# Graph layer with experts: turns of 68 edge tiles in place of 87, with two row-fetched tiles each and four sum banks

**Trace summary.** The page is one execution under the profiler, slowest core; times in us unless marked ns, Lnnn a source line. Parts: engine busy times, 40 slices in busy tenths (PEclk is TensorE's granted clock), DMA queues, the critical chain, the costliest instruction groups (busy, mean ns, idle before and its releaser), DMA issues. The chain is left out here.

```text
span 7289.9 us, 123813 instructions
## 1 busy us (share of the span) xinstructions
PE 4117.3 (56%) x20247; PEld 3581.0 (49%) x20248; DVE 3206.0 (44%) x9381; ACT 1046.4 (14%) x2189; POOL 3840.7 (53%) x3854
## 2 busy tenths in 40 slices
PE   6454455555454456655555554554555567477777
PEld 5344444444444445444444444444444456366666
DVE  6343334343333335533333333333334676455554
ACT  3000000000000003300000000000000566344444
POOL 2555555555555552655555555555555056355555
PEclk9666666666666667766666667666666755799999
DMA  5222222222222221222222222222222044333333
GB/s 154 85 81 79 75 82 80 80 81 80 78 81 78 77 82 34 92 80 77 81 79 79 79 78 78 82 79 79 78 82 80 21 101 102 90 55 55 55 55 52
DMA packets 349144, 564.21 MB, mean 77 GB/s; under 512 B 120274, under 2 KB 241490, under 8 KB 348275
## 3 DMA queue, kind: packets, MB, share of 16 engines
q0 software_dynamic: 192656, 455.65, 23.6%
q1 hardware_dynamic: 128706, 85.77, 4.4%
q10 hardware_dynamic: 27168, 17.60, 0.8%
HBM read 479.28 MB, written 79.41 MB: 77 GB/s over the span
## 5 line engine op out<-in xcount | busy, mean ns | idle before, releaser
L745 POOL DMA_INDIRECT c_messages<-h,c_indices x3060 | 2896.0, 946 | 2348.1 <-PE c_partial L767 1130.4
L767 PE MATMUL c_partial<-c_onehot,c_messages 128*128 128x128 f32 x12240 | 2651.6, 391 | 2264.6 <-DVE c_onehot L776 1720.9
L767 PEld LDWEIGHTS c_partial<-c_onehot,c_messages 128*128 128x128 f32 x12240 | 2357.5, 287 | 2554.9 <-DVE c_onehot L776 1829.6
L795 DVE TENSOR_TENSOR sums<-sums,c_partial 128x256 f32 x3132 | 1312.6, 419 | 3223.5 <-remote 1841.0
L776 DVE TENSOR_SCALAR c_onehot<-iota,edge_dst,edge_w 128x128 f32<-128x128 f32 x3138 | 1119.1, 357 | 16.1 <-PEq L100 13.1
L711 ACT ACTIVATE c_indices<-edge_src 128x87 int32 (+1 forms) x36 | 9.7, 275 | 4878.5 <-issue 3588.7
L1681 POOL DMA_INDIRECT out<-ffn_result,ffn_table x204 | 323.1, 1584 | 385.8 <-DMA out<-ffn_result,ffn_table 328.0
L1662 POOL DMA_INDIRECT ffn_rows<-tokens,ffn_table x209 | 234.4, 1121 | 73.1 <-issue 64.0
L1728 PE MATMUL ffn_ps<-ffn_w_high,ffn_hT_high 128*128 x816 | 246.9, 303 | 0.0
L1347 POOL DMA_INDIRECT table<-rt_entry,rt_slot x196 | 201.8, 1029 | 82.1 <-issue 53.3
L767 PE MATMUL c_partial<-c_onehot,c_by_row 128*128 128x128 f32 x288 | 77.4, 418 | 293.2 <-DMA c_by_row<-h 233.6
(11 more groups left out here) (173 smaller groups left out, 4363.7 us busy)
## 6 DMA issues: line engine op xcount, KB each, us to landing
c_by_row<-h SPq DMA_DIRECT2D x4608, 1.0 KB
c_by_row<-h ACTq DMA_DIRECT2D x4608, 1.0 KB
c_messages<-h,c_indices POOLq DMA_INDIRECT x3060
pi_x<-in_x SPq DMA_DIRECT2D x14, 896.0 KB
h<-pi_h ACTq DMA_DIRECT2D x14, 896.0 KB
rt_x<-in_x SPq DMA_DIRECT2D x14, 896.0 KB
out<-rt_x SPq DMA_DIRECT2D x14, 896.0 KB
tokens<-rt_tokens SPq DMA_DIRECT2D x14, 896.0 KB
```

The source lines that it names most:

```text
L745: pool.indirect_dma_start(messages[:, ring_of[p], :], None, source, bass.IndirectOffsetOnAxis(ap=indices[:, u, p:p + 1], axis=0)).then_inc ...
L767: last = pe.matmul(partial[:, p % TURN_BANKS, g * P:(g + 1) * P], rows[:, g * P:(g + 1) * P], onehot[:, p % TURN_BANKS, :], start=True, st ...
L795: dve.tensor_tensor(where, where, partial[:, p % TURN_BANKS, 0:C].rearrange("p (g n) -> p g n", g=CG), ALU.add).then_inc(s_added, 1)
```

**Old kernel.**

| | before |
|---|---|
| median of 3 runs | 7286.79 us (7282.3 to 7316.95) |
| the profiled execution, time / span | 7291.64 us / 7289.9 us |
| PE busy | 4117.3 us (56%) |
| VectorE busy | 3206.0 us (44%) |
| GpSimd busy | 3840.7 us (53%) |
| gathers (L745) | 3060, 946 ns each, 2896.0 us busy, 2348.1 us idle before them |
| row DMAs (L689) | 4608 from SyncE's queue, 4608 from ScalarE's |
| mean granted TensorE clock | 0.712 of full speed |

**Reference program.**

```python
edge_index = jnp.stack([src, dst])                      # 200000 edges, sorted by dst, 12500 nodes, C = 256
x = x + gnn(_layernorm(x), edge_index, edge_weight, ...)
x = x + ffn(_layernorm(x))                              # 8 experts, each node goes to 2

def _hconv(x, src, dst, ew, w1, b1, w2, b2, g, b):      # runs twice in gnn
    h = jax.nn.relu(x @ w1 + b1)
    msg = ew[:, None] * h[src]
    agg = jax.ops.segment_sum(msg, dst, num_segments=x.shape[0])
    h = agg @ w2 + b2
    return jax.nn.relu(_bn(h, g, b))
```

**Patch.** A turn has 68 tiles in place of 87, so there are 23 turns in place of 18 for each layer (1564 steps in place of 1566). The two tiles fetched row by row are now 58 and 67. The ring of gathered messages has 22 buffers in place of 17 and GpSimd waits every 6 gathers in place of every 5; PSUM banks, one-hot buffers and the node registers are four in place of three. As the number of turns is odd, the loops that are unrolled by two get one turn behind them. All else is as it was.

```diff
--- before.py
+++ after.py
@@ -45,15 +45,15 @@
 assert EDGE_ROWS % RING == 0 and EDGE_ROWS >= STEPS and RING % SUM_BANKS == 0 and RING % LEAD == 0
 STEP_ROOM = EDGE_ROWS + LEAD
 
-TURN = 87
-BY_ROW = (70, 86)
-TURN_RING = 17
-TURN_BANKS = 3
-TURN_CHECK = 5
+TURN = 68
+BY_ROW = (58, 67)
+TURN_RING = 22
+TURN_BANKS = 4
+TURN_CHECK = 6
 TURNS = -(-EDGE_TILES // TURN)
 ROW_SEMS = 4
 ROW_BATCH = 16
-assert TURNS % 2 == 0 and TURN % TURN_BANKS == 0 and (TURN - len(BY_ROW)) % TURN_RING == 0
+assert TURNS % 2 == 1 and TURN % TURN_BANKS == 0 and (TURN - len(BY_ROW)) % TURN_RING == 0
 MORE_FIRST = TURNS * TURN
 MORE_SUMS = -(-(STEPS - MORE_FIRST) // RING)
 assert MORE_FIRST + MORE_SUMS * RING <= EDGE_ROWS
@@ -726,25 +726,30 @@
             with act.Fori(0, TURNS // 2 - 1) as r:
                 for u in range(2):
                     turn_of(r * 2 + u, u)
+            turn_of(TURNS - 3, 0)
             act.wait_ge(s_multiplied, (TURNS - 1) * TURN + BY_ROW[0] + 1)
             fetch_rows(act, regs, 0, TURNS - 1)
 
         @block.gpsimd
         def _(pool):
 
+            def gather_turn(i, u):
+
+                gate(pool, s_index, i + 1, passed)
+                for n, p in enumerate(gathered):
+                    if n % TURN_CHECK == 0:
+
+                        last = n + TURN_CHECK - 1 - TURN_RING
+                        before = gathered[last] + TURN if last >= 0 else gathered[last]
+                        gate(pool, s_multiplied, i * TURN + (before + 1), passed)
+                    pool.indirect_dma_start(messages[:, ring_of[p], :], None, source,
+                                            bass.IndirectOffsetOnAxis(ap=indices[:, u, p:p + 1], axis=0)
+                                            ).then_inc(s_message[ring_of[p]], 16)
+
             with pool.Fori(0, TURNS // 2) as r:
                 for u in range(2):
-                    i = r * 2 + u
-                    gate(pool, s_index, i + 1, passed)
-                    for n, p in enumerate(gathered):
-                        if n % TURN_CHECK == 0:
-
-                            last = n + TURN_CHECK - 1 - TURN_RING
-                            before = gathered[last] + TURN if last >= 0 else gathered[last]
-                            gate(pool, s_multiplied, i * TURN + (before + 1), passed)
-                        pool.indirect_dma_start(messages[:, ring_of[p], :], None, source,
-                                                bass.IndirectOffsetOnAxis(ap=indices[:, u, p:p + 1], axis=0)
-                                                ).then_inc(s_message[ring_of[p]], 16)
+                    gather_turn(r * 2 + u, u)
+            gather_turn(TURNS - 1, 0)
 
         @block.tensor
         def _(pe):
@@ -779,15 +784,15 @@
             dve.sem_inc(s_added, TURN_BANKS)
             for k in range(TURN_BANKS):
                 build(k, k).then_inc(s_onehot, 1)
-            regs = [dve.alloc_register(f"{name}_node{k}") for k in range(3)]
+            regs = [dve.alloc_register(f"{name}_node{k}") for k in range(4)]
             with dve.Fori(0, TURNS) as i:
                 for p in range(TURN):
                     n = i * TURN + p
-                    if p % 3 == 0:
-
-                        dve.load(regs, t["step_nodes"][0:1, bass.ds(n, 3)])
+                    if p % 4 == 0:
+
+                        dve.load(regs, t["step_nodes"][0:1, bass.ds(n, 4)])
                         nodes = [dve.snap(r, min_val=0, max_val=NODES_PAD - 1) for r in regs]
-                    where = sums[:, :, bass.ds(nodes[p % 3], P)]
+                    where = sums[:, :, bass.ds(nodes[p % 4], P)]
 
                     dve.wait_ge(s_multiplied, TURN + n + 1)
```

**Estimate beforehand.** SyncE's row-by-row fetch was taken to pace each turn: 61 + 58 = 119 us, turn about 126 us. 23 turns, 2898 us against 2583, add 315 us per sum, about 630 in all: 7920 us, range 7500 to 8350 us.

**Effect.** Change in run time: +11.6%.

The changed kernel takes 8134.04 us (median of 10 runs, 8112.45 to 8148.53) against 7292.45 us for the kernel before on the same chips. The ratio is 1.116, with a 95% interval of 1.1135 to 1.1184: slower by about 840 us. The profiled execution has a span of 8148.1 us against 7289.9 us, 858 us more.

What follows compares the result with a forecast made beforehand.

Steps and rivals of the forecast that it cites:

- SyncE's row fetch paces the turn: In the two message sums, SyncE's queue fetching its last tile row by row, without slack, sets 143.5 us a turn before.
- a fetch has a fixed part and a part that follows the gathers: SyncE's 128 rows: 61 us alone plus 0.94 us for each of 62 gathers, 119 us; turn about 126 us.
- The kernel before was priced too low: Baseline of each message sum in the kernel before: 18 turns of 143.5 us, 2583 us.
- the saved gathers, the ring of 22 and the fourth bank are worth nothing here: In the message sums, 24 gathers saved, deeper message ring and fourth bank gain nothing while SyncE's queue paces.
- 66 gathers need only 94 us: GpSimd's gathers in a turn: even at 1.4 us each, 66 need only 94 us, below the row fetch.
- The strongest way to the other side: SyncE's rows at 0.79 us with bunched gathers: 108 us a turn, 2484 us a sum, about 7090 us; chance of faster 0.09.

**Why the prediction was right, and where its size was off.**

The prediction was 7920 us, 630 us more than the kernel before, with a range of 7500 to 8350 us; measured were 8134 us, 842 us more.

The main cause: the time of the two message sums is the number of turns times what SyncE's queue needs for one turn, the 128 DMAs of its row-fetched tile and some 7 us between two fetches, and there are 23 turns in place of 18 for each sum. A turn went from 145.4 to 133.2 us only (means over the first sum without its first and last turn), though it holds 68 tiles in place of 87. With both row fetches left out after the first turn of each sum the kernel took 6787 us in place of 8134, and with the turn alone set to 112 tiles, 7053 us.

- **That SyncE's row fetch paces the turn** was right. From one fetch to the next the queue now issues rows for 126.3 us and needs 7.2 us for the rest. TensorE's wait for row-fetched tiles went from 234 to 1315 us, and GpSimd stands 27.6 us in a turn with its ring full. With SyncE's fetch left out the kernel took 7402 us (on a chip on which the kernel before was 0.9% faster), with ScalarE's left out 7958 us: the first of the two is the pacing one.
- **That a fetch has a fixed part and a part that follows the gathers** was right, and its sizes are the term that was off. The prediction took 61 us for 128 rows alone, 62 gathers in the fetch at 0.94 us each, and 6.6 us for the rest: 126 us a turn. With the gathers left out 128 rows took 63.4 us, 2.4 us more. In the changed kernel 64 and 65 gathers fall in two fetches of 125.8 us in the mean, by the windows below, and cost (125.8 - 63.4) / 64.5 = 0.97 us each, 62.4 us in place of 58. The rest is 7.2 us, 0.6 us more. Together 133 us in place of 126. The two sums took 3059 and 3048 us where 2898 were predicted for each, 311 us too few for both. The cost of a gather is no constant: in the kernel before 83 fell in a fetch of 136.9 us (the prediction took 81), which with 63.4 us for the rows is 0.89 us each. Why it rose to 0.97 is open.
- **The kernel before was priced too low** as well: 18 turns of 143.5 us are 2583 us, but its sums took 2623 and 2621 us. In the first, the first turn took 169 us, the 16 behind it 145.4 us each, and the last 127. That takes 78 us off again: 630 + 311 - 78 = 863 us, by which the spans of the two profiled executions differ within 5 us. By the medians it is 842 us. That the two errors partly cancel is luck.
- **That the saved gathers, the ring of 22 and the fourth bank are worth nothing here** was right in effect, as turns and fetch account for the whole difference; no run put one of the three back alone. That 66 gathers need only 94 us was not: with both row fetches left out a turn took 102.2 us, 1.55 us a gather. There is less room under the row fetch than GpSimd's issue of a gather every 1.25 us suggests.
- **The strongest way to the other side**, by which the kernel would have become faster (7090 us), had rows at 0.79 us each, 108 us for a turn. Gathers did come bunched, and in the gap behind them rows went at 0.48 us. But in the bunches they went at 1.25 us (32 in 40.08 us), and the mean stayed at 0.99 us.

The windows of the changed kernel, one for each of two fetches (the fifth pair is GpSimd's gathers), with a gap between two fetches in the middle:

```profile
1018.01:1144.27 126.26, 51.22 (x252) 47.37 (x252) 42.15 (x132) 0.26 (x1) 60.61 (x64) 0.64 0.24 70
1144.27:1151.52 7.25, 4.61 (x20) 4.34 (x20) 1.28 (x5) 0.00 (x0) 0.94 (x1) 0.50 0.10 26
1151.52:1276.84 125.32, 49.21 (x252) 45.34 (x252) 42.07 (x133) 0.26 (x1) 61.50 (x65) 0.68 0.24 71
```

and one fetch of the kernel before, with its 83 gathers:

```profile
1096.77:1233.66 136.89, 72.00 (x333) 63.16 (x333) 55.22 (x172) 0.28 (x1) 77.98 (x83) 0.65 0.28 82
```

In the two fetches of the changed kernel TensorE and VectorE are busy for less than half of the time; no compute engine paces the turn.

How the turn length moves the time: SyncE's fetch and the gathers run side by side, and the slower of the two sets the turn.

| turn of | SyncE's fetch and the rest | gathers | the turn measured (first sum, mean without the first and the last) |
|---|---|---|---|
| 68 | 133 us | 66, 102 us (measured with the fetches left out) | 133.2 us, 1.96 us a tile |
| 87 | 145 us | 85, 132 us (estimate, at 1.55 us) | 145.4 us, 1.67 us a tile |
| 112 | 165 us (estimate, mean fetch of 157.5 and 7.2) | 110, 171 us (estimate, at 1.55 us) | 177.5 us, 1.58 us a tile |

At 112 tiles the turn is above both estimates; that the gathers take 1.61 us each when rows run beside them would explain it, but was not tested. That kernel has the new ring, check and banks, so its gain over 87 is not the turn length's alone; the old turn with the new ring was not run.

What slows a row was shown to be the gathers: SyncE's 128 rows took 126 us with all, 121 us without ScalarE's rows, 63.4 us without gathers. What inside the DMA path the rows and the gathers meet at was not settled. The Trainium skill, page "DMA: Bandwidth & Descriptors", section "Issuing engines are not separate DMA queues", says that DMAs started by the scalar, sync and gpsimd engines run on the same 16 DMA engines and interleave. The trace is in keeping with that, as rows of SyncE's queue took 0.48 us without gathers and 1.25 us with 26 of them in 40 us, but it doesn't show that the DMA engines are the place: their mean busy share in that stretch was only 0.29, and ScalarE's rows cost SyncE's hardly anything. So the share of busy time gave no warning of the slowdown.

**What to carry to other kernels.**

A piece of work that comes once for each turn of a loop, and can't start before the piece of the turn before is used, has a price that a shorter turn doesn't divide. Read the start-to-start time of each queue that has such a piece, split it into what is fixed and what follows the other work (here 63.4 us, 0.9 to 1.0 us for each gather and 7 us), and multiply by the new number of turns. When one pacing piece is taken away, the next one in line sets the time, so leaving out parts singly does not add up: here about 700 and 177 us singly, 1347 us together. Nor does a longer turn help without end: at 112 tiles the row fetch no longer paced it.

**What the runs showed of the hardware that was not expected.**

- Two queues that each send DMAs of one 1 KB row hardly slow each other: with no gather running, SyncE's sent 45 rows in 21.79 us while ScalarE's sent 53 in 24.75 us. That is 0.48 us for a row of SyncE's, as much as in a stretch of the kernel before in which ScalarE's sent none (23 in 10.96 us). With gathers running, ScalarE's 128 rows cost SyncE's some 5 us of 126. One indirect gather of 128 rows on GpSimd's queue costs SyncE's about 0.9 to 1.0 us, as much as two of its own rows.
- Indirect gathers that GpSimd can issue every 1.25 us came to 1.55 us each over whole turns, with a ring of 22 buffers and no rows beside them. The buffer that a check of the ring waits for was multiplied 21 us after its gather started (median), about the time in which GpSimd issues the 17 gathers between the two, so the ring is in the way. Whether a deeper ring would help these runs don't tell: in the kernel before, with 13 gathers between the two, the same time was 19 us, so part of it may be gathers that wait for each other.
